# First norm inside a written-out last turn of the attention loop, query stage by chunks, context states behind the loop

### What does this kernel compute?

```python
# B, S, D = 8, 256, 128; context of 64 rows a batch
x = _layernorm(x + _L0_attn_ref(x, W_Q, W_K, W_V, W_O))         # 16 heads, causal softmax
x = _layernorm(x + _L0_xattn_ref(x, ctx_1024, ctx_1024, ...))   # linear attention:
#   q = elu(x @ Wq.T + bq), k = elu(ctx @ Wk.T + bk), v = ctx @ Wv.T + bv
#   k = k / (norm(k over the feature) * sqrt(S)); q = q / (norm(q over a head) * sqrt(d))
#   scores = k^T v for each head (a small "state"); x = q @ scores; x @ Wo.T + bo
x = _layernorm(x + _L0_ffn_ref(x, ...))        # 14 routed experts, top 2, and 2 shared ones
x = _layernorm(x + _L1_attn_ref(x, ...))
x = _layernorm(x + _L1_xattn_ref(ctx_1024, x, Wq))
x = _layernorm(x + _L1_ffn_ref(x, ...))        # 64 experts, top 8
```

### What does the change do?

The context side ahead of the loop keeps only `ck` and `cv`; its norms, states and `G2` are computed behind the loop, between pieces of the query stage. GpSimd takes the split of `wv`, the elu of `ck` and the split of `wqh`. The loads needed late, and the rest of `xT`, are issued by ScalarE. The attention loop has three turns, and the fourth is written out; in it the statistics, factors and rows of the first norm are computed for chunks 0 to 2 as their rows are final. The query stage runs chunk by chunk, from inside the drain on. ScalarE starts with a table that holds both Exp and Ln, and squares the queries. The split of later weights on VectorE moves into the last ten slots, and TensorE reads four expert numbers at once.

```diff
+            act.preload_act_table_set("natural_log_exp_and_others")
...
-            for n in range(4):
+            def late_loads():
+                act.dma_start(xall[:, S:N], a["xT"][:, S:]).then_inc(sem("x_in"), 16)
+                act.dma_start(X, a["x"]).then_inc(sem("x_in"), 16)
+                for name, dst in (("wd", wd_in), ("abias", abias), ("wo1", wo1), ("wqe", wqe), ("wr1", wr1_in),
+                                  ("ebias", ebias), ("wsh", wsh)):
+                    act.dma_start(dst[...], a[name]).then_inc(sem("l1_in"), 16)
+            fold_high(0)
+            act.wait_ge(sem("xT_in"), 16)
+            split_x(0, 0)
+            for n in range(1, 4):
                 fold_high(n)
...
+            act.activation(ck[:, :, :], ck[:, :, :], ACT.Relu).then_inc(sem("ctx_act"), 1)
             act.activation(wqh[:, :], wx[:, 3, :], ACT.Copy).then_inc(sem("ctx_act"), 1)
+            late_loads()
...
-            with act.Fori(0, B // 2) as i:
+            with act.Fori(0, LAST) as i:
                 for k in range(STEPS):
+                    unit(i, k)
+            NORMS_AT = {6: (0, 1), 7: (2,), 8: (3,), 10: (4, 5), 11: (6,), 12: (7,), 13: (8,), 14: (9, 10), 15: (11,)}
+            for k in range(STEPS):
+                unit(LAST, k)
+                for t in NORMS_AT.get(k, ()):
+                    first_norm(t)
             exps(B * PAIRS, 0)
+            ln_hi(act, 0, 0)
+            ln_hi(act, 0, 1)
+            query_exp(0)
+            ln_hi(act, 0, 2)
+            query_exp(1)
+            query_square(0)
+            query_exp(2)
+            query_square(1)
+            for t in tiles(3):
+                first_norm(t)
+            query_log(0)
...
             # DVE
+            STATS_AT = {1: range(0, 4), 3: (4, 5), 5: (6, 7), 7: (8, 9), 9: (10, 11), 13: (12, 13)}
+            MEANS_AT = {1: 0, 7: 1, 9: 2}
...
-            for c in range(3):
-                if c == 1:
-                    copy_pt(G + 1, 1)
-                if c == 2:
-                    copy_z(G // 2 + 3, slice(1, 2))
-                dve.wait_ge(sem("acc_free"), 2 * c + 4)
-                ln_stats(dve, 0, c)
+            copy_pt(G + 1, 1)
+            ln_lo(dve, 0, 1)
+            copy_z(G // 2 + 3, slice(1, 2))
+            query_elu(0)
+            context_sums()
+            ln_lo(dve, 0, 2)
             add_out(B, G // 2 + 2)
...
+                if i >= NT - 10:
+                    split_weights(i - NT + 10)
...
             # PE, ahead of the loop
-            pe.wait_ge(sem("fold_lo"), 6)
-            pe.wait_ge(sem("consts"), 7)
-            pe.wait_ge(sem("w_vo_in"), 32)
-            pe.wait_ge(sem("acc_free"), 1)
+            pe.wait_ge(sem("fold_lo"), 3)
+            pe.wait_ge(sem("consts"), 5)
...
             # PE, behind the loop
             head_values(G, 0)
             transposes(G, 0)
+            ln_transpose(pe, 0, 0)
+            ln_transpose(pe, 0, 1)
             heads_out(G // 2 + 1, 1)
             head_values(G + 1, 2, (0,))
+            context_norms()
             transposes(G + 1, 1)
+            project_query(0)
+            ln_transpose(pe, 0, 2)
             head_values(G + 2, 2, (1,))
+            project_query(1)
             heads_out(G // 2 + 3, 3)
+            project_query(2)
+            context_states()
+            query_sums(0)
+            query_sums(1)
+            ln_transpose(pe, 0, 3)
+            context_out(range(0, 4))
+            project_query(3)
+            context_out(range(4, B))
+            query_sums(2)
...
-            def expert_of(j):
-                return pe.value_load(tei[0:1, j:j + 1], min_val=0, max_val=(E0R - 1) * HID)
+            def experts_from(j):
+                n = min(NT - j, 4)
+                _, e = nc.values_load_multi_w_load_instructions(tei[0:1, j:j + n], engines=[mybir.EngineType.PE], ...)
+                return {j + m: e[m] for m in range(n)}
```

More of the change, by code:

```diff
@@ L881, in _ @@
             act.activation(ce[:, :, :], ck[:, :, :], ACT.Exp).then_inc(sem("ctx_act"), 1)
+            act.wait_ge(sem("ctx_act"), 1)
+            act.activation(ck[:, :, :], ck[:, :, :], ACT.Relu).then_inc(sem("ctx_act"), 1)
             act.activation(wqh[:, :], wx[:, 3, :], ACT.Copy).then_inc(sem("ctx_act"), 1)
-            def split_x(b, slot):
-                act.activation(xh[slot][:, :], xall[:, ds(b * S, S)] if not isinstance(b, int) else xall[:, b * S:b * S + S],
-                               ACT.Copy).then_inc(sem("xh_done"), 1)
[L887 to L896, removed]
+            late_loads()
+            act.wait_ge(sem("consts"), 6)
             def exps(g, k):
@@ L920, in _ @@
-            exps(B * PAIRS, 0)
[L922 to L931, removed]
@@ L932, in _, with unit @@
-            for c in range(NC_):
-                act.wait_ge(sem("q_act"), NC_ + c + 1)
-                act.activation(RQ[:, c * CH:c * CH + CH], RQ[:, c * CH:c * CH + CH], ACT.Exp, scale=-0.5).then_inc(sem("q_act"), 1)
+            def unit(i, k):
+                g = i * STEPS + k
+                act.wait_ge(sem("u_ready"), g + 1)
+                act.activation(Uh[:, :], UB, ACT.Copy).then_inc(sem("u_hi"), 1)
+                exps(g, k)
+                if k % 2:
+                    t, half_ = k // 2 % 2, k // 4 % 2
+                    act.wait_ge(sem("vo_ready"), i * (STEPS // 2) + k // 2 + 1)
+                    act.activation(V[:, t, half_ * CH:half_ * CH + CH], UB, ACT.Copy).then_inc(sem("vo_done"), 1)
+                if k == 4:
+                    act.wait_ge(sem("x_in"), 32)
+                    split_x(i * 2 + 1, 1)
+                if k == 12 and i is not LAST:
+                    split_x(i * 2 + 2, 0)
@@ new lines, in first_norm @@
+            def first_norm(t):
+                act.wait_ge(sem("ln_factor"), 2 * turn(0, t // 4) + 2)
+                act.activation(X[:, t, :], X[:, t, :], ACT.Identity, scale=rs[:, t:t + 1], bias=nb[:, t:t + 1]).then_inc(sem("ln_x"), 1)
+            with act.Fori(0, LAST) as i:
+                for k in range(STEPS):
+                    unit(i, k)
+            NORMS_AT = {6: (0, 1), 7: (2,), 8: (3,), 10: (4, 5), 11: (6,), 12: (7,), 13: (8,), 14: (9, 10), 15: (11,)}
+            for k in range(STEPS):
+                unit(LAST, k)
+                for t in NORMS_AT.get(k, ()):
+                    first_norm(t)
@@ new lines, in _ @@
+            query_log(0)
+            ln_hi(act, 0, 3)
+            query_square(2)
+            query_log(1)
+            query_factor(0)
+            query_factor(1)
+            query_exp(3)
+            act.wait_ge(sem("ctx_pool"), CTX_POOL["kn_done"])
+            act.wait_ge(sem("ctx_pe"), CTX_PE["g2_ready"])
+            for b in range(B):
+                act.activation(G2[:, b, :], G2_BANKS[b % 2][:, b // 2 * 128:b // 2 * 128 + 128], ACT.Copy,
+                               scale=kn[:, b:b + 1]).then_inc(sem("ctx_act"), 1)
@@ new lines, in first_stats, with first_means @@
+            def first_stats(t):
+                dve.bn_stats(st[:, t, :], X[:, t, :]).then_inc(sem("ln_st"), 1)
+            def first_means(c):
+                for t in tiles(c):
+                    dve.wait_ge(sem("ln_st"), t + 1)
+                    last = dve.bn_aggr(mv[:, t, :], st[:, t, :])
+                last.then_inc(sem("ln_ag"), 1)
+                ln_shift(dve, c, slice(4 * c, 4 * c + 4))
+            with dve.Fori(0, LAST) as i:
+                for k in range(STEPS):
+                    unit(i, k)
@@ new lines, in _, with query_elu @@
+            STATS_AT = {1: range(0, 4), 3: (4, 5), 5: (6, 7), 7: (8, 9), 9: (10, 11), 13: (12, 13)}
+            MEANS_AT = {1: 0, 7: 1, 9: 2}
+            for k in range(STEPS):
+                unit(LAST, k)
+                if k in STATS_AT:
+                    dve.wait_ge(sem("acc_free"), {7: B, 9: B, 13: B + 1}.get(k, B - 1))
+                for t in STATS_AT.get(k, ()):
+                    first_stats(t)
+                if k in MEANS_AT:
+                    first_means(MEANS_AT[k])
+            def query_elu(c):
+                cc = slice(c * CH, c * CH + CH)
+                dve.wait_ge(sem("q_act"), Q_ACT[f"q{c}"])
+                dve.tensor_scalar(EQ[:, cc], EQ[:, cc], 1.0, -1.0, ALU.min, ALU.add).then_inc(sem("q_elu"), 1)
+                dve.wait_ge(sem("q_elu"), 2 * c + 1)
+                dve.scalar_tensor_tensor(Q[:, cc], Q_BANKS[c], bq[:, 0:1], EQ[:, cc], ALU.add, ALU.max).then_inc(sem("q_elu"), 1)
@@ L1358, in _ @@
-            for c in range(NC_):
-                dve.wait_ge(sem("ln_T"), c + 1)
-                dve.tensor_tensor(X[:, 4 * c:4 * c + 4, :], X[:, 4 * c:4 * c + 4, :], bias(2, 4), ALU.add).then_inc(sem("bo_added"), 1)
-            def add_bank(c, b):
+            first_stats(14)
+            first_stats(15)
+            first_means(3)
+            query_elu(1)
+            context_blocks()
+            query_elu(2)
+            add_bias(0)
+            add_bias(1)
+            ln_lo(dve, 0, 3)
@@ L1369, in add_query_out @@
```

(106 more changed lines are left out.)

383 lines of the change are left out of this document (177 added, 206 removed).

### Where does the old version spend its time?

The page is one execution under the profiler, slowest core; times in us unless marked ns, Lnnn a source line. Parts: engine busy times, 40 slices in busy tenths (PEclk is TensorE's granted clock), DMA queues, the critical chain, the costliest instruction groups (busy, mean ns, idle before and its releaser), DMA issues.

```text
span 995.2 us, 18013 instructions
## 1 busy us (share of the span) xinstructions
PE 909.1 (91%) x5365; PEld 740.8 (74%) x5365; DVE 802.6 (81%) x2079; ACT 559.3 (56%) x1323; POOL 414.7 (42%) x480
## 2 busy tenths in 40 slices
PE   5999999999997898998878788988999999999995
PEld 5788888888884656765767676886667888888884
DVE  3778887888788955732898999986879999999996
ACT  2666666666667453444686433526775556655565
POOL 3566767576765425536540676642640000000001
PEclk7999999999998799999997999999999999999998
DMA  7232323333224103341102112001045666566651
GB/s 267 70 120 89 113 92 110 96 101 105 95 95 170 42 17 77 82 68 40 33 13 86 60 70 86 1 1 64 1 96 170 176 177 174 174 174 174 174 158 42
DMA packets 47122, 98.29 MB, mean 99 GB/s; under 512 B 7121, under 2 KB 23441, under 8 KB 45922
## 3 DMA queue, kind: packets, MB, share of 16 engines
q1 hardware_dynamic: 44610, 92.64, 30.2%
q0 software_dynamic: 2464, 5.05, 2.6%
HBM read 75.25 MB, written 22.41 MB: 98 GB/s over the span
## 4 chain that ended last, share of the span: by engine, by line
PE 66%; DVE 16%; issue 7%; ACT 5%; POOL 2%; DMA 1%; SPq 1%; another core or an unknown queue 0%; DVEq 0%; ACTq 0%; POOLq 0%
PE PS L1898 14%; PE PS L1899 13%; PE PS L1900 13%; PE PS L1965 4%; PE PS L1953 4%; PE PS L2144 3%; DVE rb L1695 2%; PE PS L1977 2%; PE PS L2158 2%; DVE P L1265 2%; PE PS L2087 1%; ACT P L903 1%; DVE keep L1676 1%; DVE xl L1235 1%; PE PS L2093 1%
## 5 line engine op out<-in xcount | busy, mean ns | idle before, releaser
L690 POOL TENSOR_TENSOR P<-P,rl 128x256 f32<-128x256 f32 (+1 forms) x130 | 104.9, 828 | 100.1 <-DVE rl L1272 100.1
L455 POOL TENSOR_TENSOR rs<-ms,neghalf 128x4 f32<-128x4 f32 (+1 forms) x28 | 26.0, 927 | 277.0 <-DVE nm L449 276.9
L1181 ACT ACTIVATE FG<-PS 128x512 f32<-128x512 f32 x112 | 67.1, 599 | 89.4 <-PE PS L1900 89.4
L903 ACT ACTIVATE P<-P,mn 128x128 f32<-128x128 f32 (+1 forms) x260 | 114.4, 444 | 3.1 <-DVE mn L1265 3.1
L1898 PE MATMUL PS<-XTh,W 128*128 128x512 f32 x256 | 100.5, 393 | 1.3 <-DMA W<-w3s 0.4
L1900 PE MATMUL PS<-XTh,W 128*128 128x512 f32 x256 | 99.7, 390 | 0.0
L1899 PE MATMUL PS<-XTl,W 128*128 128x512 f32 x256 | 99.7, 389 | 0.0
L1265 DVE CUSTOM_DVE_ANT_0 P<-PS,cmask 128x128 f32<-128x128 f32 (+1 forms) x260 | 77.1, 352 | 26.6 <-issue 26.6
L1864 DVE TENSOR_TENSOR FHL<-FH,FHH 128x512 fp32r<-128x512 f32 x128 | 90.0, 703 | 1.2 <-ACT FHH L1167 0.9
L1881 DVE TENSOR_TENSOR FU<-FG,PS 128x512 f32<-128x512 f32 x112 | 77.0, 687 | 16.1 <-ACT FG L1181 7.8
L911 ACT ACTIVATE Uh<-PS 128x512 fp32r<-128x512 f32 x64 | 38.4, 599 | 87.4 <-PE PS L1900 87.4
(11 more groups left out here) (479 smaller groups left out, 2609.2 us busy)
## 6 DMA issues: line engine op xcount, KB each, us to landing
GI<-coef SPq DMA_DIRECT2D x56, 256.0 KB, 4.2
GW<-coef SPq DMA_DIRECT2D x56, 256.0 KB, 4.1
w3s<-WS SPq DMA_DIRECT2D x32, 384.0 KB, 2.6
W<-w3s SPq DMA_DIRECT2D x32, 384.0 KB, 3.4
Wb<-decay SPq DMA_DIRECT2D x7, 1024.0 KB, 4.5
WR<-in_w SPq DMA_DIRECT2D x32, 192.0 KB, 2.5
WR<-in_w SPq DMA_DIRECT2D x16, 256.0 KB, 2.8
w12f<-WS SPq DMA_DIRECT2D x16, 256.0 KB, 2.0
```

What stands on the lines that cost most here:

```text
L690: last = pool.tensor_tensor(v, v, f, ALU.mult)
L903: last = act.activation(P[:, slot, c:c + w], P[:, slot, c:c + w], ACT.Exp, scale=-1.0, bias=mn[:, par, q:q + 1], accum_out=ls[:, par, q:q ...
L1181: act.activation(FG[:, k % 2, :], bank(4 + k % 2), ACT.Silu).then_inc(sem("fg_done"), 1)
```

### What were the times without the change?

| what | value |
|---|---|
| median of 3 runs | 993.49 us (988.82 to 994.43) |
| profiled execution, own time | 996.92 us |
| its span in the profile | 995.2 us |
| mean granted TensorE clock | 0.967 of full speed |
| PE busy / DVE / ACT / POOL | 909.1 / 802.6 / 559.3 / 414.7 us |
| 0 to 24 us: PE busy, clock | 13.88 us, 0.81 |
| 24 to 296 us (loop): PE busy, clock | 263.79 us, 1.00 |
| 296 to 309 us: PE busy, clock | 9.89 us, 0.84 |
| 309 to 328 us: PE busy, clock | 15.81 us, 0.93 |
| 328 to 345 us: PE busy, clock | 15.61 us, 0.72 |
| 367 to 460 us (slots): PE busy, clock | 83.10 us, 1.00 |

### What was predicted before the run?

The prediction took the attention loop as bound by PE (263.79 us busy of 272). Its terms, -10 + 2.5 - 6 - 3 + 0.5 = -16 us, led from 993.5 to 977.5 us; it predicted 978 us, range 970 to 988 us.

### Did it help?

Faster: a run takes 1.7% less time than it did.

The changed kernel takes 976.24 us (median of 4 runs, 974.88 to 976.67) against 993.64 us; its ratio to before is 0.9832, with a 95% interval of 0.9813 to 0.9852. It is faster by 17.4 us, 1.7%. Measured again in a later set it took 973.79 us against 995.58 us, ratio 0.9781 (0.9765 to 0.9797). The two intervals do not overlap, so total times of different sets are compared here only where they differ by more than about 0.5%, and the rest is read from lengths of stretches in the traces.

A forecast was written before the change was run, and what follows sets the result against it.

The forecast's parts named there:

- The start: Ahead of the attention loop: with the context states gone, first Ul near 19 us instead of 29.6 us; 10 us gained.
- The loop: Last turn of the attention loop: norm statistics, factors and rows between PE's steps make PE wait; up to 2.5 us lost.
- Behind the loop: Last heads_out to last query-output addition: only chunk 3 on the chain, 20 us against 30.5 us; 6 us counted gained.
- The slots: Up product's weight load idles 15.3 us at issue: reading by fours gains 3 us; moved weight splits lose 0.5 us.
- The strongest way to end slower: Norm stalls PE 1 us in 16 steps, context work costs 10 us, splits 5 us: about 1015 us; slower: chance 0.04.

### Why was the prediction near in its sum and wrong in some of its terms?

The change was forecast at 978 us (970 to 988) and measured at 976.24 us. The total held, partly by luck: 7.1 us of gain in the loop stood in no term, and against it stood 2.5 us lost at the start and up to 4.2 us given back behind the query stage, which stood in no term either. Of the forecast's terms two were near, one missed in sign and one was too large.

The main cause of the outcome is not one part but four of similar size. The context work left the stretch ahead of the attention loop (first Ul, the low part of a projected pair of heads, 11 us earlier; with the work put back, 3 to 8 us slower in all). The first norm left the chain behind the loop (7.7 us of that stage). A small VectorE instruction that GpSimd held up eight times in the loop was moved (7.1 us of the loop, 5.8 us in all when moved alone). And the split of later weights left the query stage (4.8 us of that stage).

- **The start, forecast at 10 us gained.** The first Ul came at 17.9 us instead of 28.9 us, 11 us earlier (19 us had been forecast). TensorE idled 3.3 us behind ScalarE's nine load issues, which the forecast had counted. In the first trace 2.5 us of the gain were lost in the next two steps, as TensorE ran at 1.2 GHz from 18 to 24 us: they took 10.1 us against 7.6 us before. In a trace with the same start code and full clock there they took 8.2 us, so about 1.9 us of the loss is the clock. With the context work put back ahead of the loop the first Ul was at 29.4 us, the stage behind the loop was 3.4 us shorter, and the kernel took 979.3 us, 0.9861 of before, where the changed kernel had 0.9832 and 0.9781. So the move is worth 3 to 8 us in all.
- **The loop, forecast to lose 2.5 us in its last turn.** This step failed. The statistics, factors and rows of the norm cost the last turn next to nothing: with them or without them the loop takes 259.1 and 259.0 us from first to last Ul. And the loop gained 7.1 us elsewhere (third to last Ul, 256.0 to 249.0 us): 8 steps of 4.94 us fell to the length of their neighbours, 4.03 to 4.14 us. VectorE's split of the next batch's x stood behind GpSimd's division of the softmax and took 1.21 us there instead of 0.42 us, which delayed the next mask and Ul, and TensorE waited 0.77 us. With this split alone moved by one step the kernel of before took 987.4 us instead of 993.2 us; with it moved ahead of the division inside its own step, 985.5 us, and the loop was 7.1 us shorter. That second run excludes that VectorE's queue was merely full. The prediction had read the loop as bound by TensorE from 263.8 of 272 us busy and named no wait in its 8.2 us of idle, though eight steps of 4.94 us, with a wait of 0.77 us on Ul in them, stood in the same trace.
- **Behind the loop, forecast at 6 us gained.** From the last Ul to the last addition of a query output the stretch went from 41.9 to 35.5 us, 6.4 us, near the forecast; but undone one at a time the parts are larger than that. With the norm of the first three chunks put back behind the loop the stretch took 43.2 us (7.7 us more), with the later weights split there again 40.3 us (4.8 us more, and the kernel 5.3 us slower than one of the same set without this, which differed otherwise only in how expert numbers were read), with the context work taken out of it 32.1 us (3.4 us less). The prediction then missed the end of the stage: between that addition and the start of the router's last products 4.2 us were given back in the first trace. 28 filler passes of TensorE (products of the identity that nothing reads), which before ended before the rows were ready, now stand on the chain. With them at full clock the stretch to that start was 7.9 us against 6.6 us before, 1.3 us longer, but the router's last products then took 1.9 us in two traces at full clock instead of 3.4 us, and to their end it was 9.8 us against 10.1 us before: against the kernel before, whose clock was 0.72 from 328 to 345 us, the new order costs nothing there when its clock is full. The rest is the clock. In the first trace of the changed kernel it was 0.50 from 312 to 318 us, the fillers began 1.2 us later behind the last addition, since the products ahead of them took longer, and the fillers took 5.06 us; in its second trace they took 3.39 us, but the router's last products 3.2 us. To the end of those products the two traces gave back 2.9 and 1.0 us. Without the fillers the transposes and products themselves ran at half clock, and the kernel was not measurably faster.
- **The slots (45 pieces of expert work), forecast at 3 us gained and 0.5 us lost.** The gain was half as large. Reading expert numbers by fours saves about 1.5 us over the 45 slots (75.3 against 76.7 us on average). The forecast took much of the 15.3 us of "issue" idle ahead of one weight load for the price of the reads. With fours that idle fell to 5.7 us, but every fourth slot took about 2.4 us instead of 1.35 us: 3 x 1.35 + 2.4 = 6.45 us, no less than four slots of about 1.53 us (6.1 us). Most of the idle time had moved, not gone. The saving lies elsewhere: in each trace with single reads two or three of the eleven groups of four slots took 7.0 to 7.3 us, and with fours none behind the first took over 6.8 us; why is not shown. The weight splits in the last ten slots cost nothing that can be measured: the slots took 74.9 us without them and 74.6 to 76.0 us with them.

The strongest way to end slower (norm pieces holding up every step of the last turn, the context work wholly on the chain, weight splits in the slots) occurred in none of its parts in full: the last turn lost nothing measurable, the context work cost 3.4 us behind the loop and not 10 us, and the slots got no longer.

Open: why two sets of the changed kernel differ by 0.5% is not shown in full. The traces show different granted clocks in the first microseconds of the loop and behind it, which account for 1 to 3 us each. The two profiled executions also lie at opposite ends of their sets, 976.67 us the slowest of the first and 970.02 us the fastest of the second. What else differs between the sets was not tried.

### What carries over to other kernels?

Before calling a loop bound by its busiest engine, list the periods of its steps: steps that are 0.9 us longer than their neighbours point at a wait that may be removable, and here one line moved by one step gave about a third of the gain of a large rewrite. Place a VectorE operation on two SBUF tensors (1.21 against 0.42 us here) ahead of GpSimd's operation or behind its end, not while it runs. And cost a move by the length of its stage with one part undone at a time: idle time in front of one instruction is a gain only if it does not come back in front of another, as it did for the expert numbers.

### What did the runs show of the hardware that was not expected?

The same subtraction of 128x256 on VectorE took 1.21 us in all eight cases behind a GpSimd division and 0.39 to 0.43 us otherwise, and GpSimd's division took 1.82 to 1.84 instead of 1.61 us where it came second.

The granted clock behind a given wait was not the same in every run of the same kernel. Behind 3.3 us of idle at the start, the stretch from 18 to 24 us was granted 0.50 in one trace of the changed kernel and 0.72 in another, and 1.00 in the trace with single reads, whose code is the same up to the slots. The second one, as its window shows:

```profile
18.00:24.00 6.00, 5.64 (x29) 5.37 (x30) 4.19 (x15) 3.67 (x15) 5.04 (x7) 0.72 0.68 257
```

A difference of 1 to 3 us between two variants can thus be the clock alone, and only the stretch in which it arises tells.
